# Global and windowed attention with a gated mixture: products and side work moved one slot against the scores

### Which function is being tuned?

```python
# layer 0, per image
h = group_norm(x)                        # 32 groups
q, k, v = h @ Wq + bq, h @ Wk + bk, h @ Wv + bv
attn = softmax(q @ k.T * 128 ** -0.5)    # 4096 x 4096
x = x + (attn @ v) @ Wo + bo
# layer 1, on the tokens t
t = t + window_attention(layernorm(t))   # no softmax: (q k^T * scale) v in windows of 256 and halos
probs = softmax(layernorm(t) @ router_w + router_b)
top_p, top_i = top_k(probs, 2); top_p = top_p / sum(top_p)
t = t + sum over the two of top_p * (layernorm(t) @ expert_w[e] + expert_b[e])
```

### Which lines change?

The products start one slot later against the scores (PV_START 12), and so does all side work (SIDE_START 28). The projection of the queries moves with the side work (QUERY_LEAD 6 instead of 7), as does that of the values (VALUE_SLOT 6). Within the side work, turning and storing the gates moves one step more, from step 14 to 15. In a slot, GpSimd joins the sums ahead of its side work instead of behind it, and VectorE takes the reciprocal of the total behind the low part instead of ahead of it. No operation is added or removed.

```diff
@@ constants
-    PV_START = 11
-    SIDE_START = 27
+    PV_START = 12
+    SIDE_START = 28
@@
-    KEY_LEAD, QUERY_LEAD = 2, 7
-    VALUE_SLOT, STAT_SLOT, GROUP_SLOT, NORM_SLOT = 5, 1, 3, 5
+    KEY_LEAD, QUERY_LEAD = 2, 6
+    VALUE_SLOT, STAT_SLOT, GROUP_SLOT, NORM_SLOT = 6, 1, 3, 5
@@ GpSimd
                 if slot - 1 in TOTAL_AT:
                     part_weights(TOTAL_AT[slot - 1])
+                if slot in TOTAL_AT:
+                    join_sums(TOTAL_AT[slot])
                 if slot in SIDE_AT:
                     side(*SIDE_AT[slot])
-                if slot in TOTAL_AT:
-                    join_sums(TOTAL_AT[slot])
@@ ScalarE, side
-                    if j == 14:
+                    if j == 15:
                         store_gates(n - 3)
@@ VectorE
                 if slot in SCORE_AT:
                     take_max(*SCORE_AT[slot])
+                if slot - DELAY in SCORE_AT:
+                    split_low(*SCORE_AT[slot - DELAY])
                 if slot - 1 in TOTAL_AT:
                     invert_total(TOTAL_AT[slot - 1])
-                if slot - DELAY in SCORE_AT:
-                    split_low(*SCORE_AT[slot - DELAY])
```

### What does the profiler show before the change?

One profiled execution on the slowest core, in us unless ns is written; L12 is line 12 of the kernel. 1 busy time (PEld: TensorE's weight loads), 2 busy tenths in 40 slices (PEclk: granted clock), 3 DMA queues, 4 the chain that ended last, 5 costly groups with the idle time before them and its releaser, 6 DMA issues.

```text
span 2160.3 us, 34936 instructions
## 1 busy us (share of the span) xinstructions
PE 2012.6 (93%) x11812; PEld 1281.8 (59%) x11903; DVE 1795.9 (83%) x3204; ACT 1600.7 (74%) x3122; POOL 682.2 (32%) x1704
## 2 busy tenths in 40 slices
PE   3889999999999999999999999999999999999876
PEld 1555566655666666665666666665566666666542
DVE  4888888897888888888888898888788888888834
ACT  3788877778777777788677888777787777788720
POOL 0122233332233333332233333333333333333332
PEclk9999999999999999999999999999999999999997
DMA  2698888776788878786678777787667877777810
GB/s 68 130 173 164 159 153 153 148 134 121 141 153 151 148 146 152 147 154 135 121 140 153 151 154 151 152 151 132 119 131 147 149 149 140 144 147 146 155 32 15
DMA packets 1083173, 297.47 MB, mean 138 GB/s; under 512 B 1068156, under 2 KB 1070684, under 8 KB 1082996
## 3 DMA queue, kind: packets, MB, share of 16 engines
q1 hardware_dynamic: 1080224, 293.94, 72.5%
q10 hardware_dynamic: 2772, 1.31, 0.2%
HBM read 18.35 MB, written 8.39 MB: 12 GB/s over the span
## 4 chain that ended last, share of the span: by engine, by line
PE 61%; DVE 18%; ACT 7%; DMA 6%; issue 6%; POOL 1%; SPq 0%; DVEq 0%; POOLq 0%; ACTq 0%
PE psS L958 18%; PE ps L1060 10%; DVE probs L706 7%; PE psO L976 7%; PE psO L978 7%; PE psO L977 7%; DMA turned_p<-split 6%; DVE split L716 5%; PE ps L1014 3%; ACT probs L461 2%; PE ps L1004 2%; PE ps L1056 2%; ACT split L472 2%; PE ps L997 1%; PE ps L1032 1%
## 5 line engine op out<-in xcount | busy, mean ns | idle before, releaser
L461 ACT ACTIVATE probs<-psS,nb,sc 128x1024 f32<-128x1024 f32 x512 | 614.8, 1201 | 235.8 <-DVE probs L706 234.2
L706 DVE TENSOR_SCALAR_CACHE_REDUCE probs<-psS,nsc 128x1024 bf16<-128x1024 f32 x512 | 655.0, 1279 | 146.2 <-PE psS L958 142.8
L716 DVE SCALAR_TENSOR_TENSOR split<-probs,weight,split 128x1024 f16<-128x1024 f32 x512 | 660.0, 1289 | 27.8 <-ACT split L472 21.7
L976 PE MATMUL psO<-turned_p,vh 128*128 128x256 f16 x2048 | 558.7, 273 | 34.3 <-DMA turned_p<-split 32.3
L472 ACT ACTIVATE split<-probs,weight 128x1024 f16<-128x1024 f32 x512 | 585.4, 1143 | 5.4 <-DMA turned_p<-split 2.0
L978 PE MATMUL psO<-turned_p,vl 128*128 128x256 f16 x2048 | 558.8, 273 | 0.0
L977 PE MATMUL psO<-turned_p,vh 128*128 128x256 f16 x2048 | 558.7, 273 | 0.0
L958 PE MATMUL psS<-kh,qh 128*128 128x512 f16 x1024 | 304.9, 379 | 10.4 <-ACT probs L461 7.9
L958 PE MATMUL psS<-kh,ql 128*128 128x512 f16 x1024 | 304.6, 379 | 0.0
L958 PE MATMUL psS<-kl,qh 128*128 128x512 f16 x1024 | 304.6, 379 | 0.0
L976 PEld LDWEIGHTS psO<-turned_p,vh 128*128 128x128 f16 x2048 | 200.8, 98 | 127.0 <-ACT zg L479 36.0
(11 more groups left out here) (175 smaller groups left out, 2433.2 us busy)
## 6 DMA issues: line engine op xcount, KB each, us to landing
h<-x_in SPq DMA_DIRECT2D x32, 256.0 KB, 3.9
turned_p<-split SPq DMA_TRANSPOSE x512, 4.3
tt<-x_in SPq DMA_DIRECT2D x32, 256.0 KB, 3.8
out<-ob SPq DMA_DIRECT2D x32, 256.0 KB, 3.3
ew_s<-expert_w ACTq DMA_DIRECT2D x1, 512.0 KB
wkv_s<-l_wkvT ACTq DMA_DIRECT2D x1, 128.0 KB
bkv_s<-l_bkv_rows ACTq DMA_DIRECT2D x1, 128.0 KB
turned_p<-c_sel ACTq DMA_DIRECT2D x1, 96.0 KB
```

Of the source, the lines that this page charges most:

```text
L461: nc.scalar.activation(probs[:, k % RP, :], bank("scores", k), ACT.Exp, scale=sc[:, :], bias=nb[:, t % 2, g:g + 1], accum_out=rowsum[:, t ...
L706: v.tensor_scalar(probs[:, k % RP, 0:KG // 2].bitcast(bf16), bank("scores", k), nsc[:, :], None, ALU.mult, ALU.min, accum_out=nb[:, t % 2, ...
L716: v.scalar_tensor_tensor(split[:, k % RH, 1, :], probs[:, k % RP, :], weight[:, t % 2, g:g + 1], split[:, k % RH, 0, :], ALU.mult, ALU.sub ...
L976: mm(dst, vh[:, kt, :], high, start=(kt == 0), stop=False)
```

### What were the times without the change?

| what | before |
|---|---|
| device time, median of 3 (lowest to highest) | 2164.01 us (2162.55 to 2165.94) |
| the profiled execution: time, span | 2162.18 us, 2160.3 us |
| TensorE matmul busy | 2012.6 us (93%) |
| VectorE busy | 1795.9 us (83%) |
| ScalarE busy | 1600.7 us (74%) |
| GpSimd busy | 682.2 us (32%) |
| granted TensorE clock, mean | 0.991 of full speed |
| turning DMAs (512), issue to landing | 4.3 us median |

### What happened to the run time?

Change in run time: -0.28%.

The changed kernel takes 2157.59 us (median, 2155.96 to 2158.90) against 2163.74 us for the kernel before: a ratio of 0.9972, 95% interval 0.9964 to 0.9981. It is faster, by 6 us (0.28%) where 27 us were forecast.

The account below looks back on a forecast made before the run. The prediction took TensorE to bound the kernel where the change acts. Its terms, 26 (DMA waits) + 9 (gate parts) - 4 (ends) - 4 (new small waits), made 27 us, so 2137 us, range 2122 to 2158.

Parts of the forecast that it names:

- its largest term: First product matmul of a unit: its 32.3 us of waits for the transposing DMA would shrink, gaining 26 us.
- 4 for new small waits: Some of the gain would turn into other small waits, 4 us or so.
- the long waits: Waits up to 6.7 us, placed in the last rounds where nothing fills a slot; they would stay.
- The period, read as 64 us: TensorE in steady stretches: about once in each period of 64 us it loses 1.1 us more.
- The step on the gate parts: Transpose of the gate parts: of 26.0 us of waits for GpSimd, 9 us gained (about 23 waits of 0.4).
- 1.3 us late: Weights come about 1.3 us later, behind one low part; ScalarE takes them up about 1 us after they are made.
- The cost of the ends: One more slot without products at the start and one without scores at the end: 3 to 5 us lost.
- Leaving the order out of the sum: VectorE's 25.4 us of waits for the total would go, but nothing was counted, VectorE not being the bound.
- The strongest way to end slower: Late weights hold ScalarE until scores wait for a free bank: 38 us over 128 query tiles, 2174 us; slower 0.1.

### Why the gain was 6 us and not 27

**The main cause: a second wait stood right behind the one that was removed, and the shift made it longer.** The step of the forecast that failed is its largest term, 26 us for the wait of the first product of a chunk for the turning DMA. That wait did vanish, from 32.3 us to nothing. But the same product also needs ScalarE to have copied the last chunk's output out of the accumulator, and its wait for that rose from 2.0 to 24.1 us. So about 10 us were won at this instruction instead of 26. With the copy moved ahead of the exponential of its slot, the changed kernel fell to 2138.3 us, 19 us lower. The 28 chunks between head and tail took 15.0 us less, at a granted clock of 1.00 in both. The same move in the kernel before gave 2165.5 us, no gain, because there the DMA came in after the copy anyway. Where an instruction waits for two things, removing the later one is worth its distance to the earlier one, and not the whole wait.

**The balance.** The forecast had 31 us won by waits (26, plus 9 for the gate parts, less 4 for new small waits) and 4 us lost at the ends. By the starts of the copies, the 28 chunks between head and tail won 10.6 us, and head and tail lost 7.0 us in all. That makes 3.6 us between the two profiled executions; the medians lie 6 us apart. The measured time lies inside the stated range, 0.4 us below its upper end, but not for the reasons that gave the range.

**How much of that could have been read before.** About half of the second wait was in the trace of the kernel before. There ScalarE's copy (L479) ran like this, and the product behind it waited for both (the weight load's wait is named after the copy, the matmul's after the DMA):

```profile
812.61 0.77 ACT L479 ACTIVATE zg<-psO,cols,vsc 128x512 f32<-128x512 f32 x1
...
813.79 0.10 PEld L976 LDWEIGHTS psO<-turned_p,vh 128*128 128x128 f16 x1 [1.19 <-ACT zg L479]
...
813.82 0.27 PE L976 MATMUL psO<-turned_p,vh 128*128 128x256 f16 x1 [0.72 <-DMA turned_p<-split]
```

The last matmul ahead of the product ended at 813.10 us and the copy at 813.38 us, so 0.28 of the 0.72 us would have stayed whatever the DMA did. A run bears this out: with only the order inside the slot changed in the kernel before, the DMA was no longer last in a steady chunk, and the product waited 0.3 us for the copy. The shift made the copy later as well. It moved from a slot that holds the third key group to one that holds the fourth, and there ScalarE first waits for the joined maximum and computes the rescale (0.30 us). After the change the scores ahead ended at 817.76 us and the copy at 818.30 us: 0.54 us, to which the product's wait of 0.59 us answers.

**Where the long waits lay.** The forecast put the long waits, which it took to stay, in the last rounds. That holds for the gate parts (4 waits, 15.2 us, are left). The long ones for the DMA lay in the head: 10.2 of the 32.3 us, in 6 waits of up to 2.7 us, came in the first 260 us, and they went too. The period, read as 64 us, is 61.3 us in the trace; no term rests on it.

**The step on the gate parts was right in itself, and most of its gain was lost elsewhere.** The forecast took 9 us for the transpose of the gate parts, which would no longer wait for GpSimd. Those steady waits of 0.4 us went, 10.8 us in all. In the first three images the experts' matmul then waited 0.5 us per chunk for VectorE. The forecast expected the softmax weights, which GpSimd makes and ScalarE needs for the high part of a block, to be 1.3 us late against 1 us that ScalarE had in hand, and saw no harm. In fact ScalarE's wait for them rose from 0.6 to 87.1 us, up to 3.3 us at a time. With the reciprocal put back ahead of the low part alone, 66.6 us of it stayed. So most comes from the shift: with the side work one slot later, GpSimd's Newton steps (12 short operations of a reciprocal square root) run between the join of the sums and the weights. The chain in the changed kernel:

```profile
837.82 0.20 POOL L349 TENSOR_TENSOR noff<-nmean,rsm 128x4 f32<-128x4 f32 x1
838.00 0.27 POOL L337 TENSOR_SCALAR weight<-rescale,inverse 128x4 f32<-128x4 f32 x1
...
838.30 1.15 ACT L472 ACTIVATE split<-probs,weight 128x1024 f16<-128x1024 f32 x1 [2.13 <-POOL weight L337]
...
839.48 1.28 DVE L716 SCALAR_TENSOR_TENSOR split<-probs,weight,split 128x1024 f16<-128x1024 f32 x1 [1.32 <-ACT split L472]
840.68 0.69 DVE L653 BATCH_NORM_STATS2 bstats<-h 128x6 f32<-128x512 f32 x1
```

With the statistics of the next image (L653) moved one slot on, the wait went and the kernel took 2153.7 us, 4 us less than the changed one. The forecast's 4 us for new small waits was too small: those of TensorE for the gate inputs alone grew from 6.0 to 17.3 us, counting the last rounds. In the fourth image, with no statistics, it never appeared, and a chunk took 60.7 us there against 61.3 us before.

**The cost of the ends was mis-sized.** It was put at 3 to 5 us for head and tail together. They lost 7.0 us, and that is what was left after the head's 10.2 us of waits for the DMA had gone, with 3.8 us for the copy in their place. The head alone lost 7.5 us up to the third copy of a chunk's output. In its chunks TensorE has no expert work to fill in with, and the transposes of the normalised tile now wait 3.8 us for ScalarE instead of 1.2 us, behind the same late weights. After such a wait the clock fell:

```profile
216.65 1.11 PE L992 MATMUL ps<-ident,y 128*128 128x128 f32 x4 [3.78 <-ACT y L507]
...
217.56 1.06 PE L958 MATMUL psS<-kh,qh 128*128 128x512 f16 x2
```

A pair of score matmuls took 1.06 us here and 0.59 us elsewhere, the 1.2 GHz level against the 2.4 GHz one; the granted clock from 200 to 230 us was 0.89, and 1.00 before. The kernel before had such a stretch too, from 100 to 130 us (0.94, against 1.00 after), behind a wait of 2.73 us for the DMA. Over the whole execution TensorE was busy 4.7 us longer than before for the same instructions. The forecast had no term for that. The Trainium skill says in "TensorE: Matmul & The Clock Gate", section "What's actually happening", that the array runs at 1.2 GHz after being idle and at 2.4 GHz after being busy; the trace agrees here, with 1.06 us behind the wait of 3.78 us. The wait alone does not tell what follows: with the reciprocal put back, a wait of 3.58 us at the first transposes was followed by pairs of 0.59 us.

**Leaving the order out of the sum was wrong too.** The forecast gave the order inside the slot no price. With the old order inside the slot the changed kernel took 2229.7 us, 72 us more, because GpSimd's join came behind its Newton steps and VectorE waited 130.7 us for the total. That run also had the reciprocal ahead of the low part; with the reciprocal there and the join alone in its new place the kernel took 2151.7 us, so the 78 us between the two are the join's. Without the shift the new order took 2184.3 us, 21 us more than the kernel before, because the gate parts came later (TensorE waited 53.5 us for them instead of 26.0, and 15.2 us for the DMA instead of 32.3). Of the two moves in the order the join is what the shift needs. The reciprocal's move cost 6 us (2157.6 against 2151.7), with 5.4 us between the profiled executions already at the third copy and nearly all of it in the clock: TensorE's busy time was 2017.3 us with the move and 2008.9 us without. The strongest way to end slower that was named was that late weights hold ScalarE back until the scores wait for a free bank. The late weights were real, but the scores did not wait for them: TensorE's waits of the scores for ScalarE's exponential were 7.9 us before and 7.2 us after. What the late weights cost came by other ways, over the statistics and the gate input and in the head, and it took away part of the gain without turning the sign.

**The weights' own price changed.** GpSimd's weights took 1.22 us before (median) and 0.27 us after:

```profile
L337 POOL TENSOR_SCALAR weight<-rescale,inverse x128: 270/1220/1277, 61.2 to 2040.3; 128x4 f32<-128x4 f32 x128
```
```profile
L337 POOL TENSOR_SCALAR weight<-rescale,inverse x128: 265/267/270, 61.3 to 2035.8; 128x4 f32<-128x4 f32 x128
```

The columns are shortest, median and longest in ns. Before, they ran beside VectorE's low part, which reads two operands from SBUF, and ended with it; behind the low part they ran beside an instruction that reads PSUM, or beside none. So most of the 1.3 us by which the reciprocal came later was given back by weights that were 0.95 us shorter. Of ScalarE's 87.1 us of waits for the weights, the reciprocal's move accounts for 20.5 us (66.6 us are left without it). The Trainium skill describes this in "SBUF — State Buffer", section "SBUF: two separate sides": VectorE and GpSimd take turns on a shared pair of ports, and a VectorE instruction with two SBUF inputs holds off a GpSimd one for its whole length. The 1.22 against 0.27 us agree.

### What carries over to other kernels?

Before pricing a wait, list everything the waiting instruction waits for, with the time at which each was ready: removing the last one is worth only the distance to the one before it. Here the rest was one reordered call away, and worth three times the change itself. When work moves by a slot in a hand-made schedule, look up what it now shares its slot with on each engine (here the rescale of the sums, and a chain of 12 short operations). Price a reordering by what stands behind it in that engine's list, and not only by the consumer of the moved instruction.

### What did the runs show of the hardware?

A small GpSimd instruction (128 x 4) took 1.22 us beside a VectorE instruction that read two SBUF operands, and 0.27 us beside one that read PSUM. A single wait of 3.78 us of TensorE in the head was followed by matmuls at half speed (1.06 against 0.59 us for a pair), and waits of 1.2 us in the same place before were not (granted clock 1.00 from 200 to 230 us). The length of the wait did not settle it: one of 2.73 us was followed by the lower clock in the kernel before (0.94 from 100 to 130 us), and one of 3.58 us was not in the changed kernel with the reciprocal put back (1.00 from 140 to 170 us).
